# Attention heads of a two-layer transformer block: a 16-bit split and DMA transposes in place of an fp32 TensorE transpose ahead of two products

## The diff under test

`ON` is no longer turned by TensorE. GpSimd splits it into `OS` (a high and a low 16-bit half, laid out as four tiles of 128 columns), SyncE issues two DMA transposes from `OS` to a 16-bit `OT`, and `project` and the attention part of `back_fc2` take the five passes of `PASSES` (each 128 rows, 192 columns, 16-bit) for each half of the tokens. The four fp32 transposes, their copy `heads_T` on ScalarE and the fp32 `wproj` go. In TensorE's program `project` moves behind the first two QKV products of the step; in VectorE's the add moves behind the ranking and the split of the queries. The projection's weights are loaded with `wqkv` and carry its factor 64, which the add takes out again. GpSimd runs `split_heads` as the first thing of a step. Tiles of the first part are put into one tile, `early`, so that `OS` can use their room.

```diff
+            def transpose_heads(m):
+                s = m % 2
+                sp.wait_ge(o_lo.sem, o_lo.done(m))
...
+                for h in range(HALVES):
+                    sp.dma_start_transpose(OT[s][:, :, h * P:(h + 1) * P], OS[s][:, h, :]).then_inc(o_landed[s].sem, 16)
...
             for n in range(SEQS):
+                if n >= 3:
+                    transpose_heads(n - 3)
                 transpose_x(B_, b_x_landed, n, n % 2, B_["v"], B_["v"].freed(n))
...
+            def split_heads(S, n, s):
+                m = item_number(S, n)
+                pool.wait_ge(S["on"].sem, S["on"].done(n))
+                pool.wait_ge(o_landed[s].sem, o_landed[s].freed(m - s, 32))
+                x, v, src = OS[s], OS[s][:].rearrange("p a (t c) -> p a t c", t=4), ON[s]
+                nc.gpsimd.tensor_copy(x[:, :, 0:P], src[:, :, 0:P])
+                nc.gpsimd.tensor_copy(v[:, :, 1::2, 0:TAIL], src[:, :, P:DIM].unsqueeze(2).to_broadcast([P, HALVES, 2, TAIL])).then_inc(o_hi.sem, 1)
+                pool.wait_ge(o_hi.sem, o_hi.done(m))
+                nc.gpsimd.tensor_tensor(x[:, :, 2 * P:3 * P], src[:, :, 0:P], x[:, :, 0:P], ALU.subtract)
+                nc.gpsimd.tensor_tensor(x[:, :, P + TAIL:2 * P], src[:, :, P:DIM], x[:, :, P:P + TAIL], ALU.subtract).then_inc(o_lo.sem, 1)
             def causal_step(soon, mid, back, last, entry=None):       # GpSimd
+                if back:
+                    split_heads(B_, *back)
...
-            def heads_T(S, n, s):                                     # ScalarE
...
-                nc.scalar.copy(OT[s][:].rearrange("p a b -> p (a b)"), bank(6)[0:CH, :]).then_inc(S["o2s"].sem, 1)
...
             def causal_step(j, S, chunks, new, mid, back, last):      # VectorE; the same in ffn_step
                 if last:
                     ffn_stats(*last)
-                if back:
-                    add_projection(*back)
                 ranks(j)
                 if new:
                     split_queries(S, *new)
+                if back:
+                    add_projection(*back)
...
+            def heads_times(out, s, h, W, col, start):                # TensorE
+                for i_, (kx, kw, K) in enumerate(PASSES):
+                    i = mm(out, OT[s][0:K, kx, h * P:(h + 1) * P], W[0:K, kw, col:col + DIM], start=(start and i_ == 0), stop=(i_ == len(PASSES) - 1))
+                return i
+
             def project(n, s):
-                pe.wait_ge(B_["o2s"].sem, B_["o2s"].done(n))
+                pe.wait_ge(o_landed[s].sem, o_landed[s].done(n - s, 32))
                 for h in range(HALVES):
-                    for c in range(2):
-                        i = mm(bank(3)[:, h * DIM:(h + 1) * DIM], OT[s][:, c, h * P:(h + 1) * P], wproj[:, c, :],
-                               start=(c == 0), stop=(c == 1))
+                    i = heads_times(bank(3)[:, h * DIM:(h + 1) * DIM], s, h, wqkv, QKV, True)
                 i.then_inc(B_["pj"].sem, 1)
             def causal_step(j, S, W, chunks, new, mid, back):
-                if back:
-                    project(*back)
...
                 if new and not (causal and new[0] == 0):
                     front_product(S, *new, *W, 0)
                     front_product(S, *new, *W, 1)
+                if back:
+                    project(*back)
                 if mid:
                     mid_s2(B_, CAUSAL2, *mid, (2,))
...
-                if mid:
-                    n, s = mid
-                    transposes(bank(6), ON[s], CH, B_["on"], n, B_["o2"])
...
             def back_fc2(S, n, s, h, parts=(0, 1)):
...
-                    for c in range(2):
-                        i = mm(out, OT[s][:, c, tok], w2o[:, c, :], start=False, stop=(c == 1))
+                    i = heads_times(out, s, h, w2o, 0, False)
```

More of the change, by code:

```diff
@@ L99, in build @@
         idx = sb("idx", [P, SEQS * HALVES], I32)
-        pos = sb("pos", [P, HALVES, DIM])
+        early = sb("early", [P, 5, HALVES, DIM])
+        ln1w, ln1b, pos, ln2w, ln2b = (early[:, i] for i in range(5))
+        later = early[:].rearrange("p a b c -> p (a b c)")
         ident = sb("ident", [P, P])
@@ L116, in build @@
         W12 = sb("W12", [CH + 1, 2, DIM])
[L117 to L122, removed]
+        wqkv = sb("wqkv", [P, 4, QKV + DIM], F16)
         wrout = sb("wrout", [CH, 2, EXPERTS])
@@ L128, in build @@
         w2l = sb("w2l", [P, HT, DIM], F16)
-        w2o = sb("w2o", [CH, 2, DIM])
+        w2o = sb("w2o", [P, 4, DIM], F16)
         w1c_raw = sb("w1c_raw", [P, FC1])
@@ L175, in build @@
         r2 = carve([P, HALVES, DIM])
-        wqkv_raw = PTf[0][:, at[0]:at[0] + 2 * QKV].rearrange("p (k c) -> p k c", k=2)
+        wqkv_raw = [t[:, at[0]:at[0] + QKV + DIM] for t in PTf]
         bs = two("bs", [P, 2, 6])
@@ L198, in build @@
         rsum = two("rsum", [P, HALVES, HEADS])
-        OT = two("OT", [CH, 2, TOKENS])
+        OS = [later.bitcast(F16)[:, (6 + 4 * s) * TOKENS:(10 + 4 * s) * TOKENS].rearrange("p (h c) -> p h c", h=HALVES) for s in range(2)]
+        OT = two("OT", [P, 4, TOKENS], F16)
         h2 = two("h2", [P, HALVES, DIM])
@@ L224, in build @@
         UP = 2.0 ** 60
-        tie = ln1w[:].rearrange("p a b -> p (a b)").bitcast(BF16)[:, 0:HALVES * TOKENS].rearrange("p (h t) -> p h t", h=HALVES)
-        spare = [(ln1b, 0), (ln1b, TOKENS), (ln1b, 2 * TOKENS), (ln1w, HALVES * TOKENS)]
-        above = [t[:].rearrange("p a b -> p (a b)").bitcast(BF16)[:, at:at + TOKENS] for t, at in spare]
+        tie = later.bitcast(BF16)[:, 0:HALVES * TOKENS].rearrange("p (h t) -> p h t", h=HALVES)
+        above = [later.bitcast(BF16)[:, (HALVES + i) * TOKENS:(HALVES + i + 1) * TOKENS] for i in range(4)]
         RANK = sb("RANK", [P, HALVES, EXPERTS])
@@ L277, in build @@
         stored = [sig(f"stored{s}", 8) for s in range(2)]
+        o_hi, o_lo = sig("o_hi"), sig("o_lo")
+        o_landed = [sig(f"o_landed{s}", 16) for s in range(2)]
         b_x_landed = [sig(f"b_x_landed{s}", 16) for s in range(2)]
@@ L340, in wait_freed, with item_number @@
                 eng.wait_ge(S[name].sem, S[name].freed(n))
+        def item_number(S, n):
+            return n + (SEQS if S is C_ else 0)
         def first(stage):
@@ L427, in _ @@
             sp.dma_start(b2ab[:], d["b2"].partition_broadcast(P)).then_inc(ld_w2, 16)
-            sp.dma_start(wqkv_raw, d["wqkv"]).then_inc(ld_wqkv, 16)
-            sp.dma_start(wproj[:], d["wproj"]).then_inc(ld_rows, 16)
+            for k in range(2):
+                sp.dma_start(wqkv_raw[k], d["wqkv"][:, k]).then_inc(ld_wqkv, 16)
             sp.dma_start(wrout[:], d["wrout"]).then_inc(ld_rows, 16)
@@ L442, in transpose_x @@
                     sp.dma_start_transpose(xT[s][:, :, h * P:(h + 1) * P], XS[s][:, h, :]).then_inc(landed[s].sem, 16)
+            def transpose_heads(m):
+                s = m % 2
+                sp.wait_ge(o_lo.sem, o_lo.done(m))
+                if m < SEQS:
+                    sp.wait_ge(B_["pj"].sem, B_["pj"].freed(m))
+                elif m < SEQS + 2:
+                    sp.wait_ge(B_["pj"].sem, B_["pj"].done(m - 2))
+                else:
+                    sp.wait_ge(C_["z"].sem, C_["z"].freed(m - SEQS))
+                for h in range(HALVES):
+                    sp.dma_start_transpose(OT[s][:, :, h * P:(h + 1) * P], OS[s][:, h, :]).then_inc(o_landed[s].sem, 16)
             for n in range(SEQS):
+                if n >= 3:
+                    transpose_heads(n - 3)
                 transpose_x(B_, b_x_landed, n, n % 2, B_["v"], B_["v"].freed(n))
@@ L450, in store @@
                 sp.dma_start(dst.rearrange("a (h p) c -> p (a h) c", p=P), z[s][:]).then_inc(stored[s].sem, 16)
[L452 to L458, removed]
+            for n in range(SEQS):
+                transpose_heads(SEQS + n - 3)
+                if n < 2:
+                    transpose_x(C_, c_x_landed, n, n, B_["v"], B_["v"].done(SEQS - 2 + n))
+                else:
+                    transpose_x(C_, c_x_landed, n, n % 2, C_["hm"], C_["hm"].freed(n))
+                if n >= 4:
+                    store(n - 4, n % 2)
             for n in range(SEQS - 4, SEQS):
+                if n < SEQS - 1:
+                    transpose_heads(SEQS + n + 1)
                 store(n, n % 2)
@@ L589, in causal_step, with ffn_step @@
                     stage_masked(pool, nc.gpsimd, *entry)
-            def ffn_step(soon, mid, last, tail=None, rows=None):
+            def ffn_step(soon, mid, back, last, tail=None, rows=None):
                 S = C_
+                if tail:
+                    split_heads(B_, *tail)
+                if back:
+                    split_heads(C_, *back)
                 if rows:
@@ L615, in ffn_step @@
                         nc.gpsimd.tensor_tensor(hidl[s][:, ks], hidf[:, ks], hidh[s][:, ks], ALU.subtract).then_inc(S["hl"].sem, 1)
-            pool.wait_ge(ld_rows, 4 * 16)
+            pool.wait_ge(ld_rows, 3 * 16)
             def ties():
+                for s in range(2):
```

(55 more changed lines are left out.)

14 lines of the change are left out of this document (5 added, 9 removed).

## The program it belongs to

```python
# part B
out = einsum('bhqk,bhkd->bhqd', att_probs, v).transpose(0, 2, 1, 3).reshape(Bx, Tx, C)
h = h + out @ W_proj.T
# part C
x_attn = einsum('bhqk,bhkd->bhqd', attn, v).transpose(0, 2, 1, 3).reshape(B, N, C)
y2 = concatenate([gelu(x_mlp), x_attn], axis=-1)
o = einsum('becf,of->beco', gather(y2), w2) + b2        # w2: 384 x 960, the last 192 inputs are x_attn
```

## Where the time went without the edit

| what | value |
|---|---|
| median (lowest to highest), 3 runs | 528.35 us (525.54 to 532.13) |
| profiled execution, and its span | 525.02 us, span 523.2 us |
| granted TensorE clock, mean | 0.935 |
| PE, PEld busy | 425.2 us (81%), 317.8 us (61%) |
| DVE, ACT, POOL busy | 338.5 us (65%), 262.6 us (50%), 216.3 us (41%) |
| hardware DMA queue, share of 16 engines | 10.1% |

### One profiled run, no edit

How to read it: one execution, slowest core, us unless ns; L and a number is a source line. 1 busy time by engine, 2 the same in 40 slices (tenths; PEclk the granted TensorE clock), 3 DMA queues, 4 the chain that set the end, 5 groups by cost and what they waited for, 6 DMA issues and landing times.

```text
span 523.2 us, 10872 instructions
## 1 busy us (share of the span) xinstructions
PE 425.2 (81%) x4176; PEld 317.8 (61%) x4176; DVE 338.5 (65%) x806; ACT 262.6 (50%) x405; POOL 216.3 (41%) x351
## 2 busy tenths in 40 slices
PE   0998888874568899997997878769797979799895
PEld 0877777764536565763764745546566666667564
DVE  5015888777664788787887786766666666664601
ACT  0123555553245446644644538546554647568480
POOL 3721255454405156456355461606424242321423
PEclk9999999996677999998998999969998989999988
DMA  4953000010000110110010110101010101010000
GB/s 159 388 192 105 3 0 1 0 21 0 20 2 1 21 23 2 23 21 11 11 22 1 23 21 3 21 0 23 0 38 1 38 0 38 0 38 18 1 16 30
DMA packets 23733, 17.46 MB, mean 33 GB/s; under 512 B 18338, under 2 KB 22532, under 8 KB 23044
## 3 DMA queue, kind: packets, MB, share of 16 engines
q1 hardware_dynamic: 22916, 15.22, 10.1%
q0 software_dynamic: 768, 1.57, 0.8%
HBM read 11.02 MB, written 1.57 MB: 24 GB/s over the span
## 4 chain that ended last, share of the span: by engine, by line
PE 36%; DVE 17%; issue 7%; ACT 7%; POOL 4%; DMA 0%; POOLq 0%; SPq 0%; DVEq 0%; ACTq 0%
PE PS L1234 26%; PE PS L1393 5%; DVE ln1b L1124 4%; ACT PT L747 3%; DVE QS L1035 3%; DVE QS L1044 2%; DVE QS L1070 2%; PE PS L1468 2%; PE PS L1264 2%; PE PS L1488 1%; ACT QT L738 1%; DVE ln1w L1124 1%; POOL PT L573 1%; DVE bsr L949 1%; POOL rstd L496 1%
## 5 line engine op out<-in xcount | busy, mean ns | idle before, releaser
L1070 DVE TENSOR_REDUCE QS<-PS 128x4 f16<-128x1024 f32 (+2 forms) x88 | 101.0, 1180 | 56.6 <-PE PS L1234 55.0
L747 ACT ACTIVATE PT<-PS 128x1024 f32<-128x1024 f32 (+1 forms) x88 | 84.4, 992 | 22.9 <-PE PS L1234 22.8
L1234 PE MATMUL PS<-QT 64*128 64x256 f16 (+1 forms) x768 | 64.2, 266 | 9.2 <-ACT PT L747 3.3
L1393 PE MATMUL PS<-ident,QS 128*128 128x128 f16 x576 | 44.0, 239 | 25.1 <-DVE QS L1035 21.7
L1393 PEld LDWEIGHTS PS<-ident,QS 128*128 128x128 f16 x576 | 39.2, 108 | 29.4 <-issue 21.4
L1234 PEld LDWEIGHTS PS<-QT 64*128 64x128 f16 x768 | 25.0, 95 | 46.7 <-issue 24.3
L1234 PE MATMUL PS<-PT,VA 128*32 128x256 f32 (+1 forms) x768 | 50.1, 365 | 2.1 <-POOL PT L573 2.1
L496 POOL TENSOR_TENSOR rstd<-rv,half_neg 128x2 f32<-128x2 f32 x24 | 16.9, 702 | 66.5 <-DVE rv L957 66.0
L615 POOL TENSOR_TENSOR fold<-H,fold 128x512 f16<-128x512 f32 x24 | 27.1, 1160 | 36.0 <-ACT H L846 36.0
L764 ACT COPY OT<-PS 96x512 f32<-96x512 f32 x16 | 9.3, 582 | 64.7 <-PE PS L1264 64.7
L573 POOL TENSOR_SCALAR_AFFINE_SELECT PT<-PT 128x1536 f32<-128x1536 f32 x16 | 24.8, 1553 | 36.0 <-ACT PT L747 35.9
(11 more groups left out here) (153 smaller groups left out, 914.2 us busy)
## 6 DMA issues: line engine op xcount, KB each, us to landing
fold<-in_fold_l SPq DMA_DIRECT2D x2, 1158.0 KB, 5.7
H<-in_w SPq DMA_DIRECT2D x1, 1536.0 KB, 15.5
out<-h SPq DMA_DIRECT2D x8, 192.0 KB, 2.1
fold<-in_w SPq DMA_DIRECT2D x1, 1344.0 KB, 5.8
fold<-in_fold_r SPq DMA_DIRECT2D x1, 1152.0 KB
w1c_raw<-in_w SPq DMA_DIRECT2D x1, 672.0 KB, 15.2
PT<-in_wqkv SPq DMA_DIRECT2D x1, 576.0 KB, 13.0
xT<-XS SPq DMA_TRANSPOSE x32, 2.5
```

Source lines behind the costliest of these rows:

```text
L747: nc.scalar.activation(dst, pair_view(6 - 2 * (k % 2), nh // 2, w), ACT.Exp, scale=SCALE).then_inc(S["exp"].sem, 1)
L1070: nc.vector.tensor_reduce(dst, pair_view(2 * (k % 2), nh // 2, w), AX.X, ALU.max, negate=True).then_inc(S["max"].sem, 1)
L1234: return nc.tensor.matmul(out, l, r, start=start, stop=stop, skip_group_check=free)
L1393: i = nc.tensor.transpose(dst[:, j * TOKENS + h * P:j * TOKENS + (h + 1) * P], QS[s][:, h, 2 * b:2 * b + 2, :].rearrange("p a b -> p (a b) ...
```

## Timing with the edit

New time over old: 1.0403, so slower.

| | before | changed |
|---|---|---|
| median (lowest to highest) | 528.82 us (525.54 to 532.13, 4 runs) | 550.16 us (548.77 to 551.51, 4 runs) |
| ratio to before, 95% interval | | 1.0403 [1.0331, 1.0476] |
| profiled execution, its span | 525.02 us, 523.2 us | 551.51 us, 549.8 us |
| granted TensorE clock, mean | 0.935 | 0.876 |
| PE, PEld busy | 425.2, 317.8 us | 435.0, 320.9 us |

The change is slower by 21.3 us in the medians. Some executions of a kernel are 1 to 2% longer at a lower granted clock; in the experiments the ratios to "before" leave them out and the medians don't, so the two can differ, by most (0.8%) for the run with the same work in the shadow, whose profiled execution is such a longer one.

What follows compares the result with a forecast made beforehand. The prediction took part B to be bound by a ring through all engines, though TensorE is busiest. From 528.35 us, plus 13 for part B, minus 4 for part C, plus 3 for the last sequence: 540 us, range 526 to 552.

Steps and rivals of the forecast that it cites:

- the sign: Whole kernel: slower by over 2%, chance 0.54; within 2%, 0.33; faster by over 2%, 0.13.
- a ring through all engines: Part B's step: heads normalised, projected, added, keys split, turned, scored, maxima, next heads; lengthened by 1.6 us a step.
- The sum for part B: Part B: the change costs 1.6 us in each of 8 steps, plus 13 us.
- The landing: Part B: `ON` ready at 211.65 us, split 1.96 us, DMA transposes 4.05 us, so `OT` lands at about 217.7.
- its idle time: Part B: TensorE finishes second scores and QKV products by about 215.5 us, then stands idle for 2 us.
- the split of the keys: Part B, behind the projection's add: keys ready at 219.9 to 220.3 us instead of 219.0.
- the exps: Part B: scores of `mid` behind the projection, and exps waiting for them, come up to 1.8 us later.
- The strongest way to the other side: VectorE's early ranking and queries hide the flight, steps start 1.4 us sooner: 519 us; no separate chance given.
- The term for part C: Part C: ten 16-bit passes replace eight fp32 records, saving about 0.6 us a sequence; half counts, minus 4 over 8.
- The sum: Whole kernel: 528.35 + 13 - 4 + 3 = 540 us.
- The drain: Last sequence: no step hides the split and flight, about 6 us against 2, plus 3 us.

Runs made afterwards that it cites:

- the same work in the shadow: Kernel before, plus GpSimd's split and SyncE's DMA transposes of the heads into a tile nothing reads; 532.6 us against 528.48, ratio 1.0001.

## Review

### Why the prediction was right, and which terms were off

**The mechanism and the sign were right.** The prediction said that part B is bound by a ring through all engines and that the change lengthens it. It does: the changed kernel took 550.16 us, 4.0% over the 528.82 us before, within the range of 526 to 552. The main cause is that in six of part B's eight steps the ring waits for heads that GpSimd splits and the DMA turns. In the trace TensorE waits 14.7 us in part B for those transposes, and the seven intervals between the first and the eighth normalised heads take 144.8 us, 133.2 before. With part B put back and the change kept in part C they took 133.4 us; with the change in part B alone 144.7; with the flight made 3.7 us longer 174.0, which is 4.2 us more for each. With the same split and the same DMA transposes in the kernel before, into a tile that nothing reads, they took 130.9, and the kernel was no slower (ratio 1.0001 [0.9938, 1.0064]): the wait costs, not the work.

**The sum for part B was right in size, in part by luck.** The landing was put 6.0 us behind the finished heads, from the same operations on the rows, and TensorE took them after 5.72; its idle time was put at 2 us and was 2.02. Forecast was 1.6 us a step over 8 steps, plus 13. Measured were 11.6 us over seven intervals, and the first interval of part C, which still holds the last step of part B, took 28.15 us instead of 26.24: 13.5 us in all. But these are two effects. The first six intervals cost 8.7 us. In the last two, 4.9 us, the heads had landed before TensorE came to them; it waited 2.8 us for the transposed rows of the next products instead, ahead of which it no longer projects.

**One link of the ring was another.** Behind the add the forecast went through the split of the keys, 0.9 to 1.3 us later than before. In the changed kernel's step the keys are split by 233.96 us and turned from 235.74 on, without a wait for them: what stands between is the product that makes V, which waits for the same add and takes 1.78 us at the lower clock instead of 1.00. The turning came 2.2 us later, where the forecast had the exps up to 1.8.

**What the new order gives was rightly kept as the weaker case, but it isn't nothing.** The strongest way to the other side, 519 us, was that VectorE's ranking and queries, freed from the add, hide the flight. With the order alone, heads turned as before, the kernel took 530.9 us (ratio 1.0052 [0.9994, 1.011], not told from before). Its first six intervals of part B were 2.4 us shorter than before, 1.5 us each in the two in which VectorE ranks most, and the next two 7.7 us longer. Measured against this run the rest of the change, with the flight in it, costs 11.1 us in six intervals, 1.85 each, and nothing in the two behind them. The split and the flight with the old order were not run, so how much the order hides of the flight stays open.

**The term for part C was mis-sized: minus 4 us forecast, minus 1.4 to 1.7 measured.** Part C as a whole is 0.5 us longer in the profile, but its first interval holds the last step of part B; the other seven are 1.4 us shorter. With the change in part C alone all eight were 1.7 us shorter. The saving is there where the clock is full. In the chain of waits, TensorE's piece behind the long one and the piece that ends the second MLP product, before and then changed:

```profile
439.89 2.99 PE PS L1234 x30
...
446.22 1.19 PE PS L1234 x10
```

```profile
434.63 2.72 PE PS L1264 x31
...
440.69 0.92 PE PS L1264 x11
```

Each is 0.27 us shorter, 0.54 us for a sequence; the forecast had 0.5. But in the changed kernel the granted clock is 0.90 in part C, 0.95 before, and PE is busy for 170.7 us with fewer and cheaper passes, against 171.1. So the clock seems to take back most of what the passes save; no run holds the clock fixed to show it. The sum left the clock out.

**The drain was mis-sized: plus 3 forecast, plus 5.6 measured.** The forecast's own figures, about 6 us against 2, make 4 and not 3. The heads come 5.78 us after they are written instead of 2.43, 3.35 more. The other 2.2 us are the clock, 0.73 in the drain against 0.88: after a wait of 4.82 us the first twelve passes of the last product take 2.08 us instead of 1.15, and the whole product, up to VectorE's use of it, 6.7 instead of 4.5.

**A term was missing: what lies before part B.** The sum had nothing for part A, whose program hardly changes, and the profile has 8.8 us there; in the medians about 3.6 us are left for it (21.3 less 11.6, 0.5 and 5.6). What it is in the rows is the clock, 0.84 against 0.89 up to the first heads. The same part A took 177.4 us at 0.88 with the flight doubled and 184.8 us at 0.84 in the changed kernel. In the kernel with the shadow work, whose conversions are those of before, it took 183.1 us, with the change in part C alone 181.5; cutting the projection's weights later left it at 183.8. So it isn't shown to be the change's doing, nor is it shown that it is chance: all four runs of the changed kernel are within 2.8 us of each other, and the change in part B alone is 18.2 us slower in the medians (4.0% by the ratio), where its profile has 14.5 outside of part A. What selects the clock's course in part A stays open.

### What to carry to other kernels

In a software pipeline first find the ring that sets the step, and put a new latency against the slack of that ring, not against the load of the busiest engine: the same split and transposes cost nothing in part C, with a step of 26 us to land, except for its last sequence. In part B, where the next sequence waits for them, they delayed the projection by 4.2 us in one step, of which the step lost 2.3, and 3.7 us more of flight came out in full. A transpose on TensorE and a copy that the heads get through in 1.5 us are hard to beat by DMA, whose landing alone took 2.5 us; the Trainium skill, "DMA: Bandwidth & Descriptors", section "Rules for kernel authors", advises to issue early and to wait late, and the runs agree: part C, with work between issue and wait, gained 1.7 us, and part B, without, lost 11.6. When work is taken off TensorE and a wait is put in, count passes behind the wait at half clock: ten after a wait of 2 us, the first half of the product after one of 4.8. And when a product is moved behind another one, look at what that one waits for: in the last two steps of part B it was a transfer, and they are 4.9 us longer though the heads had landed.

### What the runs showed of the hardware

- A wait of 2.0 us of TensorE, in a step where it is otherwise busy, was followed by a granted clock of 0.65 and 0.50 for the next 4 us; ten 128x192 passes took 1.78 us there and 1.00 us at full clock. The ten passes right behind the wait still took 1.04 us.
- One pair of DMA transposes from SBUF to SBUF, 128 x 512 16-bit each, took 3.76 us from the issue of the first to TensorE's first use; one lands 2.5 us after its issue in the median, and each issue holds SyncE's queue for 1.2 to 1.3 us. A second pair behind the first cost another 3.74 us.
- 28.7 us more of GpSimd work and 32 more DMA transposes, with nobody waiting for them, cost nothing that could be measured (ratio 1.0001 [0.9938, 1.0064], so 0.6% at most).
- The clock granted in part A differed between programs that are the same there: 0.84 from 48 to 112 us in one, 0.96 in another, and with it 184.8 or 177.4 us to the same point.
